# A two-layer graph network on one core: passes counted at their end, and x loaded straight into the sums

## What was changed

The layers' loops over passes no longer read their count before they begin: the register starts at 1 and is loaded at the end of a pass. The first pass of layer 0 starts once the masks' parts, the identity and the types are made. The windows' places and the pass count are made on VectorE behind its first three steps of every pass of layer 0 (`between`). GpSimd's first four quads take their indices from `src_i` or `src_h` directly. x is loaded straight to `acc`; in a later pass it goes to columns that nothing reads, behind the sums. VectorE's addition of x, its semaphores and the zeroing of `acc` go, except for the tail tiles, and VectorE waits for the load two quads ahead instead. A window that would reach beyond the x loaded so far (`early`) sends the whole first pass to unread columns and adds one pass. The weights of layer 1 (`w1`) are made on VectorE between the layers.

```diff
+        def layer_passes(eng, kind, layer, passing):
+            count = nc.alloc_registers(f"passes{layer}_{eng.engine.value}", engines=[kind])
+            nc.regs_mov(count, 1)
+            with eng.Fori(0, count[kind]) as k:
+                k = k.with_bounds(min_val=0, max_val=MOST_PASSES - 1)
+                eng.wait_ge(layers[layer].start, k + 1)
+                passing(k)
+                eng.wait_ge(ready, 1)
+                eng.reg_load(count[kind], (passes1 if layer else passes0)[0:1, 0:1])
...
             def x_load(L, s):
+                once = s.past < 1
+                def to(t):
+                    place = once * ((s.n * T + t) * D) + (1 - once) * (DUMP + s.u * ROOM + t * D)
+                    return place.with_bounds(min_val=0, max_val=DUMP + s.u * ROOM + t * D)
+                if s.had(RING):
+                    sp.wait_ge(L.x_in[s.u], s.uses(16, ago=1))
+                    sp.sem_inc(held["sp"], 1)
                 if not s.fixed or s.n < NF // T:
-                    sp.dma_start(x_part[:, s.u],
+                    sp.dma_start(acc[:, bass.ds(to(0), T * D)].rearrange("p (t d) -> p t d", d=D),
                                  x[bass.ds(s.n * (T * P), T * P), :].rearrange("(t p) d -> p t d", p=P)).then_inc(L.x_in[s.u], 16)
...
-            nc.gpsimd.memset(acc[:, 0:HALF_ACC], 0.0).then_inc(acc_zero, 1)
+            nc.gpsimd.memset(acc[:, NF * D:], 0.0).then_inc(tail_zero, 1)
...
-                    pool.wait_ge(L.idx_in[s.u], s.uses(16))
+                    direct = s.fixed and s.n < RING
+                    if not direct:
+                        pool.wait_ge(L.idx_in[s.u], s.copies(16))
...
-            pool.wait_ge(ready, 1)
-            gathers(layers[0], 0, x)
+            pool.wait_ge(src_in, 16)
+            gathers(layers[0], 0, x, src_i)
...
-            rest_acc = acc[:, HALF_ACC:]
-            act.activation(rest_acc, zero[:, 0:1].broadcast_to([P, rest_acc.shape[1]]), ACT.Copy).then_inc(acc_zero, 1)
-            act.wait_ge(ready, 1)
...
+            dve.memset(pass_no[:], 0.0).then_inc(layers[0].start, 1)
+            dve.wait_ge(layers[0].start, 1)
...
+            between = (make_places, find_early, count_passes)
...
-                def add_x(s):
-                    dve.wait_ge(L.x_in[s.u], s.uses(16))
...
-                    to = acc[:, bass.ds(s.n * (T * D), T * D)]
-                    dve.scalar_tensor_tensor(to, x_part[:, s.u].rearrange("p t d -> p (t d)"), first_pass[:, 0:1],
-                                             to, ALU.mult, ALU.add).then_inc(L.x_added, 1)
+                def wait_for_x(s):
+                    last = s.fixed and s.n >= LOADED
+                    x_of = Step((QUADS - 1) // RING, (QUADS - 1) % RING, QUADS, s.past) if last else s.back(-X_AHEAD)
+                    dve.wait_ge(L.x_in[x_of.u], x_of.uses(16))
...
-                    if lx:
-                        add_x(x_of)
                     if lm:
                         split_rest(picked)
                     if lw:
+                        if layer == 0:
+                            wait_for_x(won)
                         add_window(won, 0, at[0])
...
+                    if layer == 0 and s.fixed and s.n < len(between):
+                        between[s.n](after)
...
             dve.nop().then_inc(layers[1].start, 1)
+            for c in range(NB):
+                to = w1 if c == 0 else wt
...
+                dve.tensor_tensor(to[:], v1[:, c].unsqueeze(1).broadcast_to([P, 2 * B, D]),
+                                  comp[:, :, c:c + 1].broadcast_to([P, 2 * B, D]), ALU.mult).then_inc(w1_made, 1)
+                if c:
+                    dve.wait_ge(w1_made, 2 * c)
+                    dve.tensor_tensor(w1[:], w1[:], wt[:], ALU.add).then_inc(w1_made, 1)
             dve.wait_ge(m_acc, GROUPS)
             edge_sums(layers[1], 1)
```

More of the change, by code:

```diff
@@ L73, in uses, with copies @@
         return (self.turn + self.past * per_pass + (1 - ago)) * each
+    def copies(self, each):
+        per_pass = (self.total - self.u - 1) // RING
+        return (self.turn + self.past * per_pass) * each
 def window(s):
@@ L167, in two_layer_rgcn @@
         span = sb("span", [P, 2, ET], I32)
-        wide = sb("wide", [P, ET], I32)
         widest = sb("widest", [P, 1], I32)
         passes = sb("passes", [P, 1], I32)
+        passes0 = sb("passes0", [P, 1], I32)
+        early = sb("early", [P, 1], I32)
+        early_f = sb("early_f", [P, 1])
+        pass_no = sb("pass_no", [P, 1])
+        passes_f = sb("passes_f", [1, 2])
+        moved_by = sb("moved_by", [P, 1])
+        at_dump = sb("at_dump", [P, 1])
+        moved_down = sb("moved_down", [P, len(WINDOWS)])
+        moved_up = sb("moved_up", [1, len(WINDOWS)])
         off0 = sb("off0", [1, QUADS, T], I32)
@@ L225, in two_layer_rgcn @@
         last_x1 = [shown[:, r] for r in range(RING)]
-        last_x1 += [x_part[:, 2 * r:2 * r + 2].rearrange("p i t d -> p (i t d)") for r in range(2)]
+        last_x1 += [spare[:, r] for r in range(2)]
         last_x1 += [w0[:].rearrange("k p b o -> k (p b o)")]
@@ L237, in two_layer_rgcn @@
         src_in = sem("src_in")
-        acc_zero = sem("acc_zero")
-        zero_made = sem("zero_made")
+        tail_zero = sem("tail_zero")
         made = sem("made")
+        types_in = sem("types_in")
+        drow_in = sem("drow_in")
+        mask_made = sem("mask_made")
+        lohi_made = sem("lohi_made")
+        ident_made = sem("ident_made")
+        is_b_made = sem("is_b_made")
+        src_h_made = sem("src_h_made")
+        w1_made = sem("w1_made")
         c_dve = sem("c_dve")
+        c_setup = sem("c_setup")
         span_out = sem("span_out")
@@ L342, in loops @@
             return ps_y[s.u % 2][:, 0:2].rearrange("n t b o -> n (t b o)").rearrange("n (j m) -> n j m", m=2 * D)
[L344 to L347, removed]
+        MOST_PASSES = -(-NT // WINDOWS[0][1]) + 1
         def high(words):
@@ L418, in edge_loads @@
             def edge_loads(L, layer, index):
-                passes_r = load_passes(sp, mybir.EngineType.SP, layer)
                 def step(s):
[L422 to L427, removed]
+                    i = s.back(-1)
+                    if i.live and i.had(RING):
+                        for h in range(2):
+                            sp.wait_ge(L.rows_in[i.u][h], i.uses(8 * T, ago=1))
+                            sp.sem_inc(held["sp"], 1)
+                        sp.dma_start(idx[:, i.u], index[:, bass.ds(i.n * T, T)]).then_inc(L.idx_in[i.u], 16)
                     m = s.back(L.turn_lag)
@@ L448, in step @@
                     if c.live:
+                        if c.fixed and c.n == 0 and layer == 0:
+                            sp.wait_ge(is_b_made, B)
                         if c.had(RING):
@@ L454, in step, with passing @@
                         show_stores(s.back(SHOW_STORE_LAG))
-                with sp.Fori(0, passes_r) as k:
-                    pass_start(sp, L, k)
+                def passing(k):
                     pipeline(sp, QUADS, SHOW_STORE_LAG if layer else L.turn_lag + 1, step, k, head=L.head,
@@ L465, in edge_loads @@
                         sp.sem_inc(held["sp"], 1)
-            sp.wait_ge(ready, 1)
+                layer_passes(sp, mybir.EngineType.SP, layer, passing)
             sp.wait_ge(src_in, 16)
@@ L509, in _, with gathers @@
                 nc.gpsimd.memset(part_rows[r:r + 1], 1.0).then_inc(bias_made, 1)
-            def gathers(L, layer, table):
-                passes_r = load_passes(pool, mybir.EngineType.Pool, layer)
+            def gathers(L, layer, table, index):
                 def gather(s):
@@ L522, in gather @@
                     for t in range(T):
+                        at = index[:, s.n * T + t:s.n * T + t + 1] if direct else idx[:, s.u, t:t + 1]
                         nc.gpsimd.indirect_dma_start(
                             out=rows[:, s.u, t], out_offset=None, in_=table,
-                            in_offset=bass.IndirectOffsetOnAxis(ap=idx[:, s.u, t:t + 1], axis=0),
+                            in_offset=bass.IndirectOffsetOnAxis(ap=at, axis=0),
                         ).then_inc(L.rows_in[s.u][t // 2], 16)
-                with pool.Fori(0, passes_r) as k:
-                    pass_start(pool, L, k)
-                    pipeline(pool, QUADS, 0, gather, k, head=2)
-            pool.wait_ge(ready, 1)
-            gathers(layers[0], 0, x)
+                layer_passes(pool, mybir.EngineType.Pool, layer,
+                             lambda k: pipeline(pool, QUADS, 0, gather, k, head=2))
+            pool.wait_ge(src_in, 16)
+            gathers(layers[0], 0, x, src_i)
             def mid(n):
@@ L561, in _ @@
                 pool.wait_ge(m_h_out[u], 16 * ((GROUPS - u + RING - 1) // RING))
-            gathers(layers[1], 1, h1_dram)
+            pool.wait_ge(src_h_made, 1)
+            gathers(layers[1], 1, h1_dram, src_h)
         @block.tensor
@@ L614, in step @@
                         windows(won)
```

(140 more changed lines are left out.)

107 lines of the change are left out of this document (34 added, 73 removed).

## The program it belongs to

```python
h = jnp.maximum(_layernorm(x), 0.0)
msg = sum over r of (h[src] * (etype == r)) @ W0[r]          # layer 0, 16 weights of 64x64
x = x + segment_sum(msg, dst)
h = jnp.maximum(_layernorm(x), 0.0)
W = einsum('rb,bio->rio', w_comp, weight)                    # layer 1, 8 bases make 16 weights
x = x + relu(segment_sum(W-messages of h[src], dst) + h_bias + h @ loop_weight)
```

## Where the time went without the edit

| quantity | before |
| --- | --- |
| time, median of 3 (us) | 1271.17 (1270.85 to 1272.9) |
| profiled execution's own time (us) | 1271.76 |
| span in the profile (us) | 1270.0 |
| busy: TensorE / VectorE / ScalarE / GpSimd | 87% / 90% / 78% / 67% |
| chain that ended last, by engine | VectorE 30%, issue 24%, TensorE 12%, ScalarE 9%, GpSimd 9% |
| granted TensorE clock, mean | 0.981 |

### Profiler output for the unedited kernel

How to read it: one execution, slowest core, us unless ns; L and a number is a source line. 1 busy time by engine, 2 the same in 40 slices (tenths; PEclk the granted TensorE clock), 3 DMA queues, 4 the chain that set the end, 5 groups by cost and what they waited for, 6 DMA issues and landing times.

```text
span 1270.0 us, 42881 instructions
## 1 busy us (share of the span) xinstructions
PE 1109.4 (87%) x11073; PEld 958.6 (75%) x11085; DVE 1137.0 (90%) x3196; ACT 989.7 (78%) x3140; POOL 854.7 (67%) x916
## 2 busy tenths in 40 slices
PE   0499999999999999998588689999999999999994
PEld 0387777787878877887477578888888888888884
DVE  6699999999999999999899558888888998889996
ACT  4788888888888888774488557777778888888994
POOL 6777767776766667660577577777777777767750
PEclk9999999999999999999799989999999999999997
DMA  3344444444444444440366533355454555556676
GB/s 91 84 98 102 100 99 96 97 99 95 94 96 92 92 93 93 90 94 14 127 259 250 202 82 78 79 114 126 95 115 114 125 117 121 120 124 139 164 161 148
DMA packets 272231, 145.33 MB, mean 114 GB/s; under 512 B 189361, under 2 KB 240689, under 8 KB 272148
## 3 DMA queue, kind: packets, MB, share of 16 engines
q1 hardware_dynamic: 237172, 116.23, 33.8%
q0 software_dynamic: 25088, 25.74, 12.8%
q10 hardware_dynamic: 9888, 2.41, 0.9%
HBM read 104.55 MB, written 38.89 MB: 113 GB/s over the span
## 4 chain that ended last, share of the span: by engine, by line
DVE 30%; issue 24%; PE 12%; ACT 9%; POOL 9%; DVEq 6%; SPq 5%; DMA 3%; ACTq 0%; POOLq 0%
POOL rows L523 9%; PE ps_y L586 8%; DVE msg L895 6%; DVE acc L944 5%; DVE masked L880 4%; DVE hot L916 3%; ACT twice L715 3%; SPq L435 3%; ACT scratch L697 3%; ACT scratch L682 2%; DVE sums L1079 2%; PE ps_w L602 2%; DVEq L970 2%; DMA rows<-h_dram,idx 1%; PE ps_t L575 1%
## 5 line engine op out<-in xcount | busy, mean ns | idle before, releaser
L586 PE MATMUL ps_y<-w,masked 128*128 128x256 f32 x3136 | 723.6, 384 | 30.8 <-DVE msg L895 28.5
L586 PEld LDWEIGHTS ps_y<-w,masked 128*128 128x128 f32 x3136 | 582.8, 191 | 127.1 <-DVE msg L895 52.1
L523 POOL DMA_INDIRECT rows<-in_x,idx x392 | 383.9, 979 | 170.5 <-issue 126.8
L523 POOL DMA_INDIRECT rows<-h_dram,idx x392 | 379.8, 969 | 133.3 <-issue 126.0
L944 DVE TENSOR_TENSOR acc<-ps_w,acc 128x128 f32 (+2 forms) x784 | 264.3, 337 | 30.3 <-PE ps_w L602 7.8
L880 DVE TENSOR_TENSOR masked<-ps_t,mask 128x512 f32<-128x512 f32 x392 | 267.5, 683 | 21.6 <-PE ps_t L575 19.1
L895 DVE COPY_PREDICATED msg<-sel,ps_y 128x256 f32<-128x256 uint8 x588 | 257.4, 438 | 28.4 <-DVE msg L895 18.8
L602 PE MATMUL ps_w<-msg,hot 128*128 128x64 bf16 x2176 | 214.6, 193 | 8.0 <-DVE acc L944 8.0
L715 ACT ACTIVATE twice<-rows,shift,rstd 128x128 f32<-128x128 f32 x392 | 161.5, 482 | 76.9 <-DVE shift L871 69.8
L602 PE MATMUL ps_w<-low,hot 128*128 128x64 bf16 x2176 | 214.4, 192 | 0.0
L602 PE MATMUL ps_w<-rest,hot 128*128 128x64 bf16 x2176 | 214.3, 193 | 0.0
(11 more groups left out here) (99 smaller groups left out, 1103.8 us busy)
## 6 DMA issues: line engine op xcount, KB each, us to landing
mask<-mask_dram SPq DMA_DIRECT2D x784, 64.0 KB
x_dram<-acc SPq DMA_DIRECT2D x49, 256.0 KB, 2.0
h_dram<-shown SPq DMA_DIRECT2D x49, 256.0 KB, 2.0
x_part<-in_x SPq DMA_DIRECT2D x97, 128.0 KB
dense<-x_dram SPq DMA_DIRECT2D x42, 256.0 KB
out<-dense SPq DMA_DIRECT2D x42, 256.0 KB
rows<-in_x,idx POOLq DMA_INDIRECT x392
rows<-h_dram,idx POOLq DMA_INDIRECT x392
```

The lines of the kernel that those rows point to most:

```text
L523: nc.gpsimd.indirect_dma_start(out=rows[:, s.u, t], out_offset=None, in_=table, in_offset=bass.IndirectOffsetOnAxis(ap=idx[:, s.u, t:t + 1 ...
L586: mm = pe.matmul(ps_y[s.u % 2][:, t].rearrange("e b o -> e (b o)"), masked[:, s.u % 2, p, t * P:t * P + P], weights(p), start=(p == 0), st ...
```

## On the chip

Change in run time: -1.6%.

| quantity | after |
| --- | --- |
| time, median of 4 (us) | 1251.42 (1250.34 to 1253.67); before, the same runs: 1272.04 |
| ratio to before | 0.9839, 95% interval 0.9826 to 0.9851 |
| profiled execution's own time (us) | 1250.87 |
| span in the profile (us) | 1249.1 |
| busy: TensorE / VectorE / ScalarE / GpSimd | 88% / 89% / 78% / 67% |

The kernel became 20.6 us faster. 1237 us had been forecast, 34 or 35 us faster. The page of the changed kernel: the busy times, and the chain that ended last, by engine and by line.

The account below looks back on a forecast made before the run. VectorE was taken to bound the start and layer 0, where ScalarE and TensorE wait for it. 1271 - 16 (start) - 23 (layer 0) + 3 (weights) + 2 (counts) = 1237 us, between 1220 and 1254.

Parts of the forecast that it names:

- The start: Set-up before layer 0: first gather at 11 to 12 us, fourth step near 40 us instead of 57.15; 16 us gained.
- Layer 0: Layer 0's quads: VectorE loses the addition of x, TensorE and SyncE leave little room; 0.24 us a quad, 23 us over 98.
- The 0.40 us of the addition: VectorE in layer 0: the addition of x, 476 ns in its row, was put at about 0.40 us of VectorE's cadence.
- Between the layers: Between the layers: 15 moved operations of 0.69 us for the second layer's weights, mostly hidden behind stores and gathers; 3 us cost.
- Pass counts loaded at the layers' ends: End of each pass: loading the count costs about 1 us per layer on the path, 2 us in the sum.
- No thrown-away pass: Layer 0: no pass added; the strongest danger was a first pass counted early and thrown away, another 550 us, 1800 in all.

## Afterwards

### Why the prediction was right in its way and short in its size

The main cause of the measured 20.6 us: about 13.6 us came from the earlier start, and 10.8 us from taking x's addition off VectorE in layer 0, after which SyncE's queue, and no longer VectorE, set that layer's pace at a flat 5.58 us a quad. In layer 1 4.2 us were lost and at the end 0.5 us, and the stage between the layers was 1.2 us shorter (20.9 us in all of the profiled span).

- *The start: 16 us forecast, 13.6 us measured.* The mechanism was right: with the places and the pass count moved behind its first steps, VectorE's set-up no longer held the start. The first gather went out at 11.03 us, within the 11 to 12 us forecast (the 8.67 us read as the landing of the inputs was VectorE's idle time ahead of it, which ended at 8.81 us). The fourth step came at 44.19 us instead of near 40, since the early test and the pass count held VectorE for some 13 us in front of the third and fourth steps, and less of them than forecast fell into waits for ScalarE.
- *Layer 0: 23 us forecast, 10.8 us measured.* This is the term that was mis-sized. The forecast named SyncE's queue as nearly full and knew that it would compute the load's place, but took 0.24 us a quad after it; 0.11 us came. With the addition alone taken out of the kernel before, layer 0 gained 20.3 us (544.3 to 524.0), near the forecast; the change then lost half of that again by making SyncE's own step longer. Before the change SyncE waited 18.3 us in 440 us of layer 0, some 0.2 us a quad and nearly all of it in the second half, so it had little to spare. Then the gap ahead of its load of x grew from 0.25 to 0.50 us in the mean, and its step to 5.58 us without one wait that the profile lists from 100 to 520 us. With the choice of the load's place taken out alone, layer 0 took 7.7 us less and the kernel 1243.9 us instead of 1251.4; with x also issued only every second quad, 1237.7 us, and then SyncE waited 15.8 us for VectorE again. That relieved kernel won 21.5 us in layer 0, close to the 23 us forecast: the size on VectorE was nearly right, and SyncE took half of it back.
- *The 0.40 us of the addition.* Read as VectorE's price it was too high: the split behind it waits for the choice before it, and the addition covered that wait. The interval between them fell by 0.26 us. With the addition removed from the kernel before, and only the waits that hung on it changed, the time was 1252.6 us: 19 us gained, not the 39 us of 0.40 us a quad. The forecast's 0.24 us lay close to the 0.26 us, but it was reached by leaving room for TensorE and SyncE and not by this, so that nearness is luck.
- *Between the layers: 3 us of cost forecast, none measured.* The 15 operations for the second layer's weights ran while the stores and gathers did. The stretch was 1.2 us shorter, which is within its spread: 139.4 to 141.5 us over the kernels with these operations there, 138.3 to 140.7 us over those without.
- *Pass counts loaded at the layers' ends: 2 us forecast.* No row stood behind this figure. VectorE's pause between layer 0's last sum and the next stage grew by 0.1 us, and the stretch behind the last quad of layer 1 by 0.5 us. Layer 1 itself took 4.2 us more, which was not forecast. With the copy of the indices put back into its quad's own step, layer 1 took 506.9 us against 510.2 us and the kernel 1248.5 us, but kernels with the earlier copy lay between, so that cause is likely and not settled.
- *No thrown-away pass.* The forecast's strongest danger was a first pass that is sent to unread columns and made again. GpSimd made 376 gathers by copied indices and 16 by the direct ones in layer 0, 392 as before: one pass.

The forecast's range held the time; its likeliest value was 14 us too low: 12 us in layer 0, 4 us in layer 1, 2.4 us at the start and 1 us in the time taken for the kernel before, less nearly 6 us of costs between the layers and at the ends that did not come. That the time stayed inside the range is in part luck: had these costs come, it would have been some 1257 us, above the range's 1254.

What the Trainium skill says bears on this: "Perfetto Trace Analysis", section "What 'DMA-bound' means", names the issuing sequencer as one of the things that a kernel can be bound on, known by a track solid with DMA slices. Here the track was not solid: issues filled 3.4 us of the changed kernel's 5.58 us (means from 100 to 520 us), and the other 2.2 us stood between issues, as register and semaphore work without one wait that the profile lists.

### What to carry to other kernels

Before work is taken off the engine that sets a loop's pace, read the step time of every other engine and of the queue that issues the loads, with the gaps between issues counted as work, and part by part: here the mean margin of 0.2 us lay nearly all in the second half. The smallest margin caps the gain, and an address chosen at run time on a full queue spends that margin. Price an operation by the interval between its neighbours with and without it: where it covers a wait of the next one, part of it stays. A pace that ignores a growing work size, as the flat 5.56 to 5.60 us here, is a sign that the engine doing that work has stopped being the limit.

### What the runs showed of the hardware that had not been expected

- A load of 128 rows with a slowest dimension of 2 in its source, in place of two of 64 rows, made a step of SyncE's queue 6.72 us instead of 5.58 us, though it has two issues fewer and the same bytes; the packets fell by 60 a quad.
- Behind these loads, the selectors' copies took 1.21 us to issue instead of 0.55 us and the loads of x 0.75 us instead of 0.39 us, while the copies of the indices stayed near 0.5 us: here the delay stood in the duration of later issues, and the profile lists no wait of SyncE. What lengthened them is not shown.
- Working out one load's address with a choice between two places cost SyncE's queue 0.15 us of gap ahead of that load (0.50 us with the choice, 0.35 us without), and its step 0.10 us; over layer 0 this was 7.7 us.
